# Attention with a sandwich norm: GpSimd weighs before it adds, and the output products trade places with a transpose

**Profile.** One profiled execution on the slowest core, in us unless ns is written; L12 is line 12 of the kernel. 1 busy time (PEld: TensorE's weight loads), 2 busy tenths in 40 slices (PEclk: granted clock), 3 DMA queues, 4 the chain that ended last, 5 costly groups with the idle time before them and its releaser, 6 DMA issues. The chain is left out here.

```text
span 1843.6 us, 51382 instructions
## 1 busy us (share of the span) xinstructions
PE 1689.9 (92%) x16578; PEld 1420.5 (77%) x16594; DVE 1440.9 (78%) x4986; ACT 1150.2 (62%) x3347; POOL 941.0 (51%) x1255
## 2 busy tenths in 40 slices
PE   5899999999999999999999984699999999999997
PEld 4677777777777777777777773588888888888886
DVE  5787778878778787787787863789888888888884
ACT  3677677777777777777777772355554455555552
POOL 3666666666666666666666661323333333433322
PEclk9999999999999999999999997799999999999998
DMA  5222223223223223232232220000010000000000
GB/s 180 72 70 74 73 73 77 74 69 82 70 74 78 73 76 76 68 82 69 74 79 73 72 55 29 13 2 19 24 31 19 19 19 19 19 19 18 19 17 20
DMA packets 104696, 100.00 MB, mean 54 GB/s; under 512 B 20706, under 2 KB 70755, under 8 KB 104291
## 3 DMA queue, kind: packets, MB, share of 16 engines
q1 hardware_dynamic: 103680, 96.79, 20.5%
q10 hardware_dynamic: 866, 1.26, 0.2%
HBM read 22.47 MB, written 8.39 MB: 17 GB/s over the span
## 5 line engine op out<-in xcount | busy, mean ns | idle before, releaser
L294 POOL TENSOR_TENSOR qk<-turned_ab,swapped_b 128x512 f32<-128x512 f32 x256 | 326.9, 1277 | 391.4 <-DMA swapped_b<-turned_ab 338.7
L370 ACT ACTIVATE probs<-scores,neg_max 128x256 f32<-128x256 f32 (+1 forms) x1024 | 424.1, 436 | 81.4 <-DVE neg_max L488 81.3
L488 DVE CUSTOM_DVE_ANT_0 scores<-scores,mask_sb 128x256 f32<-128x256 f32 (+1 forms) x1024 | 329.4, 394 | 160.1 <-PE scores L630 157.1
L477 DVE SCALAR_TENSOR_TENSOR turned_ab<-qk_p,bqk_sb,turn_sb 128x512 f32<-128x512 f32 x512 | 359.7, 744 | 55.5 <-PE qk_p L593 43.4
L357 ACT ACTIVATE probs_T<-turned_p 128x768 f32<-128x768 f32 x256 | 212.5, 830 | 184.2 <-PE turned_p L641 182.8
L593 PE MATMUL qk_p<-x_hl,w_hl 128*128 128x256 f32 x1536 | 254.6, 302 | 38.2 <-DVE turned_ab L477 31.4
L593 PEld LDWEIGHTS qk_p<-x_hl,w_hl 128*128 128x128 f32 x1536 | 201.7, 192 | 89.2 <-DVE turned_ab L477 62.5
L1204 PEld LDWEIGHTS down<-w_sb,mid 128*128 128x128 f32 x2048 | 248.1, 192 | 10.3
L968 ACT ACTIVATE mid<-up 128x512 f32<-128x512 f32 x256 | 149.4, 606 | 168.1 <-PE up L1195 162.9
L1204 PE MATMUL down<-w_sb,mid 128*128 128x128 f32 x2048 | 250.0, 275 | 0.0
L641 PE MATMUL turned_p<-ident,probs 128*128 128x128 f32 x1536 | 216.6, 277 | 32.1 <-POOL probs L304 25.1
(11 more groups left out here) (114 smaller groups left out, 2694.3 us busy)
## 6 DMA issues: line engine op xcount, KB each, us to landing
swapped_b<-turned_ab SPq DMA_DIRECT2D x1024, 64.0 KB, 2.0
x_in<-in_x SPq DMA_DIRECT2D x32, 128.0 KB, 2.1
x_res<-in_x SPq DMA_DIRECT2D x32, 128.0 KB, 2.3
x<-x_new SPq DMA_DIRECT2D x32, 128.0 KB, 1.9
xb<-x SPq DMA_DIRECT2D x16, 256.0 KB, 3.3
xr<-x SPq DMA_DIRECT2D x16, 256.0 KB, 3.1
out<-fin SPq DMA_DIRECT2D x64, 64.0 KB, 1.8
w_sb<-in_w SPq DMA_DIRECT2D x2, 1024.0 KB, 8.9
```

The source lines that it names most:

```text
L294: pool.tensor_tensor(qk[row.parity][:, side, 2 * j:2 * j + 2, :], turned_ab[n % 4][:, 0, :, :], swapped_b[n % 4][:, :, :], ALU.add).then_i ...
L370: last = act.activation(probs[u % 4][:, h, at:at + keys], scores[u % 2][:, h, at:at + keys], ACT.Exp, scale=-1.0, bias=neg_max[u % 4][:, t ...
L477: last = dve.scalar_tensor_tensor(out=turned_ab[n % 4][:, :, c, :], in0=part, scalar=bqk_sb[:, col:col + 1], in1=turn_sb[:, side, :, :], o ...
L488: last = dve.tensor_tensor_reduce(s, s, mask_sb[:, COLS - keys:COLS], -1.0, 3.0e38, ALU.add, ALU.min, neg_max[u % 4][:, t, h:h + 1])
```

**Starting point.**

| what | number |
|---|---|
| TensorE, VectorE, ScalarE, GpSimd busy over the span | 92%, 78%, 62%, 51% |
| TensorE busy from 150 to 1000 us | 809.18 of 850 us, clock 1.00 |
| GpSimd adds a projection's halves (L294) | 256 times, 1277 ns |
| GpSimd weighs one unit (L301, L304) | 615 ns and two of 488 ns |
| ScalarE copies transposed probabilities out of PSUM (L357) | 830 ns |
| VectorE turns one projection (L477) | two of 744 ns |
| first score product of five steps that follow each other | at 783.85, 791.93, 800.72, 809.49 and 817.26 us |

**Computes.**

```python
# x: (32 rows, 256 positions, 128); 16 heads of 64; all float32
def first(x):
    n = layernorm(x)
    q, k, v = split(n @ W_in.T + b_in)           # each (32, 256, 1024), seen as 16 heads
    q, k = rope(q, sin, cos), rope(k, sin, cos)  # y_lo = lo*cos + hi*sin; y_hi = hi*cos - lo*sin
    att = softmax(where(causal, q @ k.T / 8, -inf))   # per row and head
    y = (att @ v).reshape(32, 256, 1024)
    return x + layernorm(y @ W_out.T + b_out)

def second(x):                                   # attention over the 32 rows, 16 heads of 8
    n = layernorm(x)                             # then 8 experts, top 2, width 256
    x1 = n + attention(layernorm(n))
    return x + layernorm(x1 + experts(layernorm(x1)))
```

**Patch.** GpSimd does the same work in another order: in each half step it weighs first and adds the halves of a projection after that. Of the side jobs, both output products go to even places, between the two projections of steps 2 and 3; the transpose `xT` goes to the odd place of step 3, and the empty place is now the odd one of step 2. VectorE follows: it adds the bias to an output product in the middle of steps 2 and 3 and not at the head of steps 3 and 4, and makes the low half of the new input (`low_half_x`) at the head of step 4, after its maxima, and not in the middle of step 3.

```diff
-        SIDE_JOB = ["v2", "v3", None, "out0", "xT", "out1", "v0", "v1"]
+        SIDE_JOB = ["v2", "v3", "out0", None, "out1", "xT", "v0", "v1"]
...
             def step(b):
                 for s in range(STEPS):
-                    for back, ahead in ((-2, 1), (-1, 2)):
+                    for ahead, back in ((1, -2), (2, -1)):
+                        row, u = unit(b, 2 * s, ahead)
+                        if row.exists():
+                            weigh(row, u)
                         row, n = unit(b, 2 * s, back)
                         if (row + 1).exists():
                             add_turned(row + 1, n)
-                        row, u = unit(b, 2 * s, ahead)
-                        if row.exists():
-                            weigh(row, u)
...
                         maxima(row, u + 1)
-                    if s in (2, 3) and prev.exists():
-                        add_bias(prev, s - 2)
+                    if s == 3 and new.exists():
+                        low_half_x(new)
                     if row.exists():
                         invert_sums(row, u)
...
                         normalise_end(new)
-                    if s == 2 and new.exists():
-                        low_half_x(new)
+                    if s in (1, 2) and prev.exists():
+                        add_bias(prev, s - 1)
                     if s == 3 and prev.exists():
                         finish(prev)
```

**After the run.** Run time went down by 3.1%.

The changed kernel takes 1786.7 us (median of 4 runs, 1784.98 to 1788.77) against 1845.86 us for the kernel before beside it (1841.54 to 1847.04). The ratio is 0.9686, with a 95% interval of 0.9671 to 0.9701: 59 us faster. The direction was forecast.

A forecast was written before the change was run, and what follows sets the result against it. TensorE was taken to set the pace in the attention part, busy 95% of the time. Terms summed to 1.15 us a row, 37 us over 32 rows, lowered to 34: 1811 us predicted, range 1798 to 1832 us.

The forecast's parts named there:

- earlier weighing: In steps 1 and 4, GpSimd weighing earlier gives perhaps 0.15 us a row; the second projection still waits for VectorE.
- irregular first rows: No term of their own: one row's gain of 1.15 us was taken over all 32 rows, 37 us.
- terms for steps 2 and 3: Gains from covered waits and denser neighbours: 0.6 us in step 2 and 0.55 us in step 3.
- the output products cover waits: Between the projections, the product covers TensorE's waits: 0.29 and 0.34 us in step 2, 0.43 us in step 3.
- the wait left in step 2: After step 2's empty odd place the next transpose waits for ScalarE's 0.83 us copy; 0.3 us taken back.
- 0.15 us off for the low half: In step 4 the first value projection waits for VectorE's 0.41 us job, replacing a nearly 0.3 us bias addition.
- The alternative in which the kernel gets slower: Late ScalarE copy, and VectorE held up in step 4: 2 us a row lost, about 1873 us; slower given 0.06.
- 3 us taken off for waits that might come back: Over the attention rows, some gain may return as new waits, so 37 us was lowered to 34 us.

**Why the prediction was right in direction and wrong in size.**

**The main cause.** The gain comes from TensorE's own idle time in the attention part, where it was busy about 95% of the time before, and it needs both halves of the change. Moving the two output products between a step's two projections lets TensorE work while VectorE turns the first projection and ScalarE copies the heads. Weighing ahead of the addition takes GpSimd's weighing out from behind an addition that waits for a DMA. After the change TensorE is busy for 98% of the same stretch (836.21 of 850 us from 150 to 1000 us, against 809.18 before). Alone, GpSimd's new order saved 15 us (1841.01 to 1826.29 us) and the new places 26 us (to 1815.13 us). Together they saved 59 us beside their own runs of the kernel before (1845.86 to 1786.7 us), or 54 us if 1841.01 us is set against 1786.7. In a steady row it is 0.20 and 1.02 us alone against 1.65 us together. The missing 0.43 us a row, 14 us in 32 rows, is the work of the two together.

**The steps that failed.** The prediction had this mechanism and forecast 34 us, and two of its terms were wrong. It put the earlier weighing at 0.15 us a row, and step 1 alone gave 0.42. It put the irregular first rows at nothing, and they gave 8.4 us. Its terms for steps 2 and 3 were low as well, by 0.21 us a row together. It summed the steps with both halves in place, so what the two halves do together is inside these terms and is not one more that was missing.

**Right, a little low: the output products cover waits.** The prediction gave 0.6 us for step 2 and 0.55 us for step 3, for the waits for VectorE and GpSimd that the product hides and for denser neighbours; the trace shows 0.68 us in each (8.78 to 8.10). The price of a product in either place was measured. Cutting 7 of its 8 matrix products saved 2.54 us a row in the old places, with GpSimd's new order in both cases, and 1.24 us a row in the new ones. So that work costs 1.30 us a row less between the projections. With the products cut so short, the kernel takes nearly the same time in both arrangements, 1735.0 and 1734.1 us.

**Right, with one side unseen: the wait left in step 2.** The prediction took back 0.3 us because the next transpose, behind the empty place, must wait for ScalarE's copy of the last one. The trace after has 0.25 us there. It names no engine for it, but the copy ends at 786.55 us and the transposes start at 786.65. What the prediction did not see is the other side: with the new order alone, step 2 grew from 8.78 to 9.00 us, as TensorE ran into a wait of 0.82 us for ScalarE's copy of the heads. The moved product covers that too. Against the kernel that has only GpSimd's order, step 2 is 0.90 us shorter (9.00 to 8.10).

**Mis-sized: step 1.** The earlier weighing was put at 0.15 us a row, on the argument that the second projection must wait for VectorE anyway. That holds for the wait before the second projection. It does not hold for the next step's first transpose, which in the kernel before waits for GpSimd as well (0.16 us at 791.13 us, 0.27 us at 824.64 us) and has nothing ahead of it to hide the wait. Step 1 fell from 8.13 to 7.71 us, 0.42 us, with GpSimd's order alone as with the whole change: 13 us in 32 rows and not 5.

**Left out: the beginning.** The prediction multiplied one steady row by 32. But in the kernel before, the first 11 rows took 10.1 us more than 11 steady rows, and in the changed one 1.7 us more. One step of the kernel before took 11.51 us in place of 8.78. Its lines, GpSimd's timeline and then TensorE's:

```profile
152.27 1.28 POOL L294 TENSOR_TENSOR qk<-turned_ab,swapped_b 128x512 f32<-128x512 f32 x1 [4.00 <-DMA swapped_b<-turned_ab]
153.52 0.60 POOL L301 TENSOR_TENSOR probs<-probs,inv 128x256 f32<-128x256 f32 x1
154.11 0.96 POOL L304 TENSOR_SCALAR probs<-probs,inv 128x256 f32<-128x256 f32 x2
...
155.13 1.54 PE L641 MATMUL turned_p<-ident,probs 128*128 128x128 f32 x6 [2.05 <-POOL probs L304]
```

The data for the weighing had been there since the step before; it stood in GpSimd's program behind an addition that waited 4.00 us for the swapped copy. The Trainium skill, page "TensorE: Matmul & The Clock Gate", section "Architectural detail: the array is 16× 32×32, not 1× 128×128", says that the queues of ScalarE and VectorE are strictly first in, first out, and GpSimd's too, for each of its cores. This trace agrees, with 2.05 us of TensorE's time lost behind 4.00 us of GpSimd's. That the DMA was the cause, and not the 1.28 us of the addition, was shown: with the addition left in its old place but without its wait for the copy, the kernel before took 1824.54 us, every step within 0.02 us of the kernel with the new order, and the excess at the beginning was gone.
**Right: step 4.** The prediction took 0.15 us off for the low half, which the first value projection now waits for. Step 4 grew from 7.86 to 8.00 us. In a step 4 after, the low half ends at 767.59 us and the value projection starts at 767.65, 0.98 us after the projection ahead of it; before it was 0.84 us (812.45 and 813.29 us).

**The alternative in which the kernel gets slower** had ScalarE's copy of the high half of the new input come late and hold up VectorE. In the trace after, VectorE makes the low half right behind its maxima (767.17 us) and is at the reciprocal at 767.51 us. Nothing was held up.

**The sum.** Predicted were 1.15 us a row, 37 us, with 3 us taken off for waits that might come back. Measured were 1.65 us a row, about 52 us, and 8.4 us at the beginning. Of the 0.5 us a row that were missing, step 1 is 0.27 and steps 2 and 3 together are 0.21. Taking 3 us off was wrong as well: beyond the 0.25 us in step 2, which had been counted, hardly any wait came back, since each part of the change covers the waits that the other one alone leaves behind.

**What stays open.** Step 4 of the changed kernel takes 7.92 us in one row and 8.08 in the next, in turn. The kernel before has the same pattern, with 7.79 and 7.95 us, so it is not due to the change; its cause was not tried. VectorE's new order was never run apart from the new places, so its share of their gain is not known. Nor was it tried whether VectorE's statistics could stand elsewhere.

**What to carry to other kernels.**

On an engine that works in order, put the instruction whose data are ready ahead of the one that waits for a DMA, even if both have slack on average: the slack is used up in the rows where the DMA is late. When one engine must wait between two of its own jobs, move the longest independent job into that gap and count its price as its length less every wait that it covers, not only the one that the trace shows today. Two such repairs are not to be added up from one trace: shortening one step moves the next wait, so look for what a neighbour's unchanged work will run into.

**What the runs showed of the hardware.**

The swapped copies land 2.0 us after their issue in the median, before and after. The Trainium skill, page "DMA: Bandwidth & Descriptors", section "Anatomy of one DMA — SWDGE (gpsimd) path", gives about 2.0 us as the fixed cost of a DMA issued by GpSimd, most of it for the receipt of the write. The copies here have 64 KB each and are issued by SyncE, and their 2.0 us agrees in size; what it consists of, no run here shows. The spread in the first rows is wide: in the kernel before, from 60 to 240 us, the slowest of the swaps took 3.6 us to land and one issue took 1.87 us where the median is 0.59. That the excess of 10.1 us in the first 11 rows comes from the wait for these copies was shown, since it went when the wait was removed; why they are late there was not tried. From 500 to 700 us the slowest took 2.7 us.

TensorE's granted clock is 0.983 in the mean before and 0.985 after, and in the attention part it is 1.00 nearly everywhere. There is one exception, in the kernel before. TensorE had been busy for 3.08 us of the 5 us up to 155 us, when it waited 2.05 us for GpSimd; in the next 5 us the mean granted clock was 0.66, a mixture of the two levels (2.4 and 1.2 GHz), and then 1.00 again. The two rows give the window in us, its length, the busy time (and instructions) of TensorE, its weight loads, VectorE, ScalarE and GpSimd, the granted clock, the DMA share and GB/s:

```profile
150.00:155.00 5.00, 3.08 (x32) 2.25 (x28) 4.97 (x25) 4.30 (x21) 2.73 (x4) 1.00 0.37 94
155.00:160.00 5.00, 4.87 (x29) 4.88 (x30) 1.74 (x4) 0.94 (x3) 4.31 (x7) 0.66 0.21 52
```

In the changed kernel the granted clock is 1.00 throughout from 35 to 1060 us. So the clock has a part in the result, but a small one, about 1 of the 59 us.
